# Moving the transposed maxima behind the second branch's queries, and one check of row sums behind the joint, in an attention and feed-forward kernel

## The chip, the cores and the metric

The kernel runs on one core of a Trainium2 chip. The metric is the device time of one execution in microseconds (us), lower is better. PE is TensorE, DVE is VectorE, ACT is ScalarE, POOL is GpSimd and SP is SyncE, which issues most DMAs.

## What is computed

The input x is 4 batches of 2048 tokens of 256 features. It is normalised; then two branches of attention with 8 heads of 16 features work on its first 128 features, the first on them as they are, the second on a smoothed copy (a recurrence with level and trend over the tokens). A feed-forward net follows, and a second, separate net works on the normalised input. Cut to what matters:

```python
xn = layernorm(x)
x1 = layernorm(xh + mha(xh, wq1, ..., bo1), g1, be1)      # xh = xn[:, :, :128]
xs = holt(xn, 0.1, 0.1)
x2 = layernorm(xsh + mha(xsh, wq2, ..., bo2), g2, be2)    # xsh = xs[:, :, :128]
y = concatenate([x1, x2])
attn = layernorm(y + relu(y @ w_ff1.T + b_ff1) @ w_ff2.T + b_ff2, g_ff, be_ff)
out = x + attn + relu(xn @ W1 + b1) @ W2 + b2
```

## The kernel before, in words

Each engine has its own program, written out by hand, and they meet on counting semaphores. For a batch b the order is: a prologue, which prepares keys, queries, values and bounds of both branches; the attention, 16 units of 32 steps in which ACT's exponentials (L783) set the pace; and the nets, which finish the batch. The batches are joined: `middle(b)` runs the attention of b, then the prologue of b+1, then the nets of b. These three stretches between two attentions, at about 546, 1155 and 1767 us of the span, are called the joints; the prologue of the first batch and the end of the last one have an order of their own.

**PSUM slots.** Four slots are used in turn. `FastOrder` numbers the uses of a prologue (`take`); use j stands in slot j mod 4. PE's `free(j)` waits until DVE has counted use j - 4 as read on `work_read`, ACT and DVE wait for use j on `work_made`. In a joint the uses of the second branch are, before the change: keys 15 and 16, transposed maxima of the first branch 17, queries 18 and 19, values 20 and 21, y 22, the way back of the smoothed copy 23 and 24, maxima 25 and 26.

**One projection.** `project(a, which)` on PE (L1492, L1496) makes keys or queries, ACT's `round_part` (L726) writes the rounded half of them as f16 into `p_sb`, DVE's `split` (L1103) the rest. SP's `part_out` (L490) then writes both halves to DRAM, 1024 KB each time, from where they are later loaded into the stacks `k_st` and `q_st` (`fill`, L469).

**The maxima.** DVE's `maxima(a)` (L1120) takes a bound per row from sampled scores; PE's `turn(b, a)` (L1424) transposes them; DVE's `turn(a)` (L1130, L1132) scales and splits them into `negmax_t`; SP's `max_out` (L494) writes them to DRAM; POOL's `next_max` loads them into `q_st` (L475).

**SP's order in a joint** is written out: `part_out` of the first branch's keys and queries, `max_out(b, 0)`, `part_out` of the second branch's keys (called k1 below), `part_out` of its queries (q1), then the load of x4 (L547), twelve fills of the next stacks (L469), `max_out(b, 1)`. Each has a wait ahead of it, so what stands behind a wait waits too:

```python
def prologue(b):
    part_out(b, 0, 0)
    part_out(b, 0, 1)
    ...
    max_out(b, 0)
    part_out(b, 1, 0)
    part_out(b, 1, 1)
```

**The nets** use `p_sb` again, for the hidden layer's halves, so ACT waits in `middle` until all four writes of parts have landed:

```python
    prologue(b + 1, b)
    hold(act, k_out, 16 * 2 * (b + 2) + 16)
    hold(act, q_out, 16 * 2 * (b + 2) + 16)
    nets(b)
```

ACT then writes a block twice (L798, L799), POOL subtracts (L646), ACT may be two blocks ahead of POOL, and PE's second layer (L1708) waits for POOL's blocks. DVE's `nets` begins with `first_y` of the last chunk (statistics L849, L852, a reciprocal root L832 to L843, L858), whose result POOL scales (L626, L628) behind its eighth L646 and L639.

**The check of row sums.** `check_sums` (L930, L932, L934) compares `den` and its reciprocal `rden` with a limit and leaves the least result in a column of `fine`, which is read at the kernel's very end. In a joint it stands behind `state_read()` and ahead of `add_projection` (L945), which waits for PE's output projection (L1313). PE waits for L945 before it goes on to the transposes of the next input (L1436).

Of the kernel before, what the change touches and what calls it, by code (L numbers as in the profile page):

```python
# [57 lines left out]
UNITS2 = 2 * UNITS  # L58
# [25 lines left out]
class Semaphores:  # L84
# [3 lines left out]
    def __init__(self, new):  # L88
        self.x_in = [new(f"x_in_{cc}") for cc in range(CHUNKS)]
        self.xn_ready = new("xn_ready")  # L90
        self.xn_used = new("xn_used")
        self.work_made = new("work_made")
        self.work_read = new("work_read")
        self.state_saved = new("state_saved")
        self.state_made = new("state_made")
        self.first_part = new("first_part")
        self.parts_ready = new("parts_ready")
        self.act_saved = new("act_saved")
        self.k_out = new("k_out")
        self.q_out = new("q_out")  # L100
        self.diag_ready = new("diag_ready")
        self.all_ready = new("all_ready")
        self.negmax_ready = new("negmax_ready")
        self.negmax_parts = new("negmax_parts")
        self.m_out = new("m_out")
        self.stack_in = [new(f"stack_in_{g}") for g in range(GROUPS)]
        self.scores_made = new("scores_made")
        self.exp_done = new("exp_done")
        self.pv_done = new("pv_done")
        self.o_read = new("o_read")  # L110
        self.out_made = new("out_made")
        self.out_read = new("out_read")
        self.nets_in = new("nets_in")
        self.hid_made = new("hid_made")
        self.hid_read = new("hid_read")
        self.net_done = new("net_done")
        self.second_in = new("second_in")
        self.second_ready = new("second_ready")
        self.second_out = new("second_out")
        self.y_ready = new("y_ready")  # L120
        self.yt_made = new("yt_made")
        self.yt_saved = new("yt_saved")
        self.ff_read = new("ff_read")
        self.back_in = new("back_in")
        self.o_ready = new("o_ready")
        self.stored = new("stored")
        self.step = new("dve_steps")
# [65 lines left out]
class FastOrder:  # L193


    def __init__(self, opening):
        self.n, self.act_saves = 0, 0
        if not opening:
            self.state, self.holt = self.take(1), self.take(2)
            self.holt_saved = self.keep(2)  # L200
        self.turn, self.turn_saved = self.take(4), self.keep(4)
        self.k, self.q, self.v, self.max, self.negmax = [self.take(2)], [self.take(2)], [self.take(2)], [self.take(2)], []
        self.v_saved = [self.keep(2)]
        if opening:
            self.state = self.take(1)
            self.negmax.append(self.take(1))
            self.holt = self.take(2)
            self.holt_saved = self.keep(2)
        self.k.append(self.take(2))
        if not opening:  # L210
            self.negmax.append(self.take(1))
        self.q.append(self.take(2))
        self.v.append(self.take(2))
        self.v_saved.append(self.keep(2))
        self.y, self.back = self.take(1), self.take(2)
        self.back_saved = self.keep(2)
        self.max.append(self.take(2))
        self.negmax.append(self.take(1))
        self.uses = self.n
# [10 lines left out]
def build(nc, x, packed, w_ff, w_ffn, out):  # L230
# [8 lines left out]
    with ctx:  # L239
# [71 lines left out]
        def fast_programs():  # L311
# [514 lines left out]
            def vector_program(dve):  # L826
# [102 lines left out]
                def check_sums(b, n):  # L929
                    step(dve.tensor_scalar(den[:, :], den[:, :], SUM_LIMIT, None, ALU.is_le))  # L930
                    step.settle()
                    step(dve.scalar_tensor_tensor(den[:, :], rden[:, :], SUM_LIMIT, den[:, :], ALU.is_le, ALU.mult))  # L932
                    step.settle()
                    step(dve.tensor_reduce(fine[:, ds(CHUNKS2 * b + n // 2, 1)], den[:, :], AX.X, ALU.min))  # L934
                    step.settle()
# [106 lines left out]
                def prologue(b, before=None):  # L1042
# [54 lines left out]
                    def split(a, which, i):  # L1097

                        parts, first = ((k_parts, order.k), (q_parts, order.q))[which]
                        use, lo, hi = first[a] + i, i * SLOT, (i + 1) * SLOT  # L1100
                        n = 4 * (2 * b + a) + 2 * which + i + 1
                        dve.wait_ge(first_part, n)
                        dve.scalar_tensor_tensor(parts[:, 1, lo:hi], slot[use % 4][:, :], bqk[:, 2 * a + which:2 * a + which + 1],  # L1103
                                                 parts[:, 0, lo:hi], ALU.add, ALU.subtract).then_inc(parts_ready, 1)
                        dve.wait_ge(parts_ready, n)
                        dve.sem_inc(work_read, 1)

                    def sample_keys():
                        dve.tensor_tensor(k_diag[:, :, :], k_parts[:, 0:1, 0:S:S // SAMPLE].broadcast_to([P, HEADS, SAMPLE]),
                                          c("own").rearrange("p (h n) -> p h n", n=1).broadcast_to([P, HEADS, SAMPLE]),  # L1110
                                          ALU.mult).then_inc(diag_ready, 1)
# [24 lines left out]
                    if before is not None:  # L1136
                        evict(before, UNITS2 - 1)
                        second_sums()
                        invert(0)
                        local_states()  # L1140
                        invert(1)
                        next_state(2)
                        attended(before, UNITS2 - 1)
                        next_state(3)
                        state_read()
                        check_sums(before, UNITS2 - 1)
                        add_projection(before, UNITS2 - 1)
                        smoothed()
                    turned()
# [19 lines left out]
                        split_smoothed()  # L1169
                    for i in range(2):  # L1170
                        split(1, 0, i)
                    if before is not None:
                        turn(0)
                        dve.sem_inc(work_read, 1)
                    sample_keys()
                    for i in range(2):
                        split(1, 1, i)
                    values(1)
                    if before is not None:
                        low_y(before, 0, slot[order.y % 4])  # L1180
# [64 lines left out]
                def nets(b):  # L1245
                    first_y(b, CHUNKS - 1)
                    for cc in range(CHUNKS):
                        if cc + 1 < CHUNKS:
                            low_y(b, cc + 1, slot[2 + (cc + 1) % 2])
                        finish(b, cc)  # L1250

                def middle(b):
                    attention(b, True)
                    prologue(b + 1, b)
                    nets(b)

                def last(b):
# [50 lines left out]
            def tensor_program(pe):  # L1308
# [117 lines left out]
                def prologue(b, before=None):  # L1426
# [57 lines left out]
                    def project(a, which):  # L1484
                        first = (order.k, order.q)[which][a]
                        high, low = (xs_hi, xs_lo) if a else (xt_hi[:, 0], xt_lo[:, 0])
                        for i in range(2):
                            free(first + i)
                            pe.wait_ge(xs_rounded if a else xt_rounded, 2 * b + i + 1)
                            for k in range(2):  # L1490
                                for part in range(2):
                                    pe.matmul(slot[(first + i) % 4][:, k * CHUNK:(k + 1) * CHUNK], wqk_parts[:, part, 2 * a + which, :],  # L1492
                                              high[:, (2 * i + k) * CHUNK:(2 * i + k + 1) * CHUNK], start=(part == 0), stop=False)
                            pe.wait_ge(xs_split if a else xt_split, 2 * b + i + 1)
                            for k in range(2):
                                mm = pe.matmul(slot[(first + i) % 4][:, k * CHUNK:(k + 1) * CHUNK], wqk_parts[:, 0, 2 * a + which, :],  # L1496
                                               low[:, (2 * i + k) * CHUNK:(2 * i + k + 1) * CHUNK], start=False, stop=True)
                            mm.then_inc(work_made, 1)
# [59 lines left out]
                        carried(3)  # L1558
                    pe.wait_ge(work_read, w0 + order.holt + 2 + 4)
                    project(1, 0)  # L1560
                    if before is not None:
                        turn(b, 0)
                    project(1, 1)
                    values(1)
                    if before is not None:
                        free(order.y)
# [1106 lines left out]
```

## Time and profile before

| | us |
|---|---|
| median of 3 runs | 2486.03 |
| lowest and highest of them | 2483.67, 2487.41 |
| the profiled execution | 2488.85 |
| span of its instructions | 2487.3 |
| busy: PE, ACT, DVE, POOL | 2327.5, 2175.4, 1510.0, 381.1 |
| PE's mean granted clock, as a share of full speed | 0.991 |

All times on the trace are us from the start of the span. "Idle before" is the time an engine stood before an instruction, and behind the arrow stands what ended it. A name such as `DVEq` is an engine's sequencer, which only counts a semaphore. The chain of waits goes back from the last instruction to what released each one.

### The profile page before, as it was taken

The numbers are of one execution on the slowest core, as the hardware profiler recorded it, in microseconds if no ns is written. First come the engines' busy times: TensorE is split into PE (matmuls) and PEld (weight loads), VectorE is DVE, ScalarE is ACT, GpSimd is POOL, SyncE is SP. The second block draws the span as 40 slices with busy tenths as digits, with TensorE's granted clock in tenths as the row PEclk, the third lists the DMA queues.
The fourth block names the chain that finished last, engine by engine and source line by source line (L and its number), as shares of the span: only waits on it lengthen the run. The fifth ranks groups of instructions, "written<-read, shape, count | busy, mean of one in ns | idle before, by whom it ended". The sixth has DMA issues, their size and how long they took to land.

```text
span 2487.3 us, 117958 instructions
## 1 busy us (share of the span) xinstructions
PE 2327.5 (94%) x54593; PEld 1086.4 (44%) x54593; DVE 1510.0 (61%) x3325; ACT 2175.4 (87%) x2427; POOL 381.1 (15%) x375
## 2 busy tenths in 40 slices
PE   6899999999999999999999999999999999999997
PEld 4333333346633333334663333333565333433355
DVE  6355555567745555655874555555677555556577
ACT  5899999976499999996659999999756999999953
POOL 1200110003510020000441002000054000100153
PEclk9999999999999999998999999999999999999999
DMA  8100210005110030000611003000161000300002
GB/s 226 56 21 22 49 42 12 8 7 131 52 45 21 21 63 12 12 8 7 131 52 46 20 21 64 12 12 8 40 114 53 12 12 18 58 12 12 8 14 61
DMA packets 49876, 99.22 MB, mean 40 GB/s; under 512 B 7888, under 2 KB 32464, under 8 KB 48992
## 3 DMA queue, kind: packets, MB, share of 16 engines
q1 hardware_dynamic: 42880, 76.92, 11.2%
q0 software_dynamic: 6496, 14.69, 3.8%
q8 instruction: 428, 7.01, 1.2%
q14 instruction: 72, 0.59, 0.1%
HBM read 57.45 MB, written 34.08 MB: 37 GB/s over the span
## 4 chain that ended last, share of the span: by engine, by line
ACT 64%; PE 21%; issue 8%; DVE 3%; DMA 2%; POOL 1%; SPq 0%; DVEq 0%; ACTq 0%; POOLq 0%
ACT p_sb L783 41%; ACT area L783 21%; PE slot L1708 5%; PE slot L1688 5%; PE slot L1611 4%; PE slot L1593 2%; POOL p_sb L646 1%; DVE p_sb L1103 1%; DMA m_dram<-negmax_t 1%; DMA part_dram<-p_sb 1%; ACT area L798 1%; ACT p_sb L799 1%; PE slot L1480 1%; PE slot L1668 0%; PE slot L1492 0%
## 5 line engine op out<-in xcount | busy, mean ns | idle before, releaser
L783 ACT ACTIVATE p_sb<-slot 128x1024 f32<-128x1024 f32 x1360 | 1305.0, 1080 | 10.7 <-PE slot L1593 10.1
L1593 PE MATMUL slot<-q_st,k_st 50*32 50x512 f16 x16384 | 844.9, 381 | 96.7 <-ACT p_sb L783 51.5
L1611 PE MATMUL slot<-p_sb,v_sb 64*32 64x512 f32 x10880 | 718.5, 589 | 1.2 <-issue 1.1
L783 ACT ACTIVATE area<-slot 128x1024 f32<-128x1024 f32 x688 | 685.8, 1078 | 32.1 <-PE slot L1593 31.6
L1593 PEld LDWEIGHTS slot<-q_st,k_st 50*32 50x32 f16 x16384 | 233.1, 89 | 903.6 <-ACT p_sb L783 582.7
L1611 PE MATMUL slot<-area,v_sb 64*32 64x512 f32 x5504 | 363.9, 590 | 2.6 <-ACT area L783 2.3
L976 DVE SCALAR_TENSOR_TENSOR second<-slot,second 128x256 f32<-128x256 f32 x64 | 27.0, 421 | 412.1 <-PE slot L1409 412.1
L952 DVE TENSOR_REDUCE hid_one<-slot 128x256 f32<-128x512 f32 x256 | 164.8, 686 | 134.1 <-PE slot L1383 129.4
L1611 PEld LDWEIGHTS slot<-p_sb,v_sb 64*32 64x32 f32 x10880 | 193.5, 106 | 46.1 <-issue 4.6
L901 DVE TENSOR_REDUCE o_sb<-slot 128x512 f32<-128x1024 f32 x64 | 78.4, 1225 | 208.6 <-PE slot L1611 208.6
L1708 PE MATMUL slot<-wf_parts,p_sb 128*128 128x256 f16 x1536 | 175.6, 273 | 6.2 <-POOL p_sb L646 6.2
L1688 PE MATMUL slot<-area,wf_parts 128*128 128x512 f16 x768 | 170.4, 382 | 2.4 <-DVE area L1002 2.4
L646 POOL TENSOR_TENSOR p_sb<-area,p_sb 128x512 f16<-128x512 f32 x128 | 149.4, 1168 | 106.4 <-ACT p_sb L799 102.0
L1386 PE MATMUL slot<-xt_parts,w_parts 64*32 64x512 f16 x4096 | 164.5, 377 | 0.2 <-DVE hid_one L952 0.2
L1708 PEld LDWEIGHTS slot<-wf_parts,p_sb 128*128 128x128 f16 x1536 | 148.6, 98 | 32.2 <-POOL p_sb L646 10.6
L626 POOL TENSOR_TENSOR resid<-resid,con 128x1024 f32<-128x1024 f32 x16 | 38.0, 2372 | 806.5 <-DVEq L992 806.5
L1412 PE MATMUL slot<-w_parts,hid_parts 64*32 64x512 f16 x4096 | 160.7, 375 | 0.2 <-issue 0.2
L469 POOL DMA_DIRECT2D k_st<-part_dram x48 | 24.2, 509 | 803.7 <-PE slot L1611 802.9
L798 ACT ACTIVATE area<-slot,bf_grown 128x512 f32<-128x512 f32 x128 | 87.9, 687 | 52.1 <-PE slot L1688 39.9
L1383 PE MATMUL slot<-xt_parts,w_parts 64*32 64x256 f16 x4096 | 131.1, 269 | 0.0
L918 DVE RECIPROCAL rden<-den 128x256 f32<-128x256 f32 x64 | 112.1, 1752 | 5.2
L1688 PEld LDWEIGHTS slot<-area,wf_parts 128*128 128x128 f16 x768 | 74.6, 98 | 91.7 <-DVE area L1002 2.6
(137 smaller groups left out, 2345.9 us busy)
## 6 DMA issues: line engine op xcount, KB each, us to landing
part_dram<-p_sb SPq DMA_DIRECT2D x16, 1024.0 KB, 4.3
xn<-x SPq DMA_DIRECT2D x16, 512.0 KB, 4.1
second<-x SPq DMA_DIRECT2D x32, 256.0 KB, 2.8
ffn_dram<-second SPq DMA_DIRECT2D x32, 256.0 KB, 2.0
area<-ffn_dram SPq DMA_DIRECT2D x16, 512.0 KB, 5.1
out<-area SPq DMA_DIRECT2D x15, 512.0 KB, 3.3
k_st<-part_dram SPq DMA_DIRECT2D x24, 256.0 KB, 11.8
k_st<-part_dram POOLq DMA_DIRECT2D x48, 128.0 KB, 3.8
```

The source lines that it names most:

```text
L646: pool.tensor_tensor(h_lo[:, m, :], h_one[:, m % 2, :], h_hi[:, m, :], ALU.subtract).then_inc(hid_ready, 1)
L783: act.activation(ring[n % RING], slot[n % 2][:, :], ACT.Exp, scale=0.25 / GROW ** 2).then_inc(exp_done, 1)
L798: act.activation(h_one[:, m % 2, :], bank, ACT.Relu, bias=bf_grown[:, m:m + 1])
L918: step(dve.reciprocal(rden[:, cols], den[:, cols]))
L952: dve.tensor_reduce(hid_one[:, z, :], both, AX.X, ALU.add).then_inc(hid2_read, 1)
L1383: mm = pe.matmul(out_[:, 0:HALF_TOK], w1_lo[rows_of(r), f, at:at + ROW], xt_hi[rows_of(r), f, tok], start=False, stop=(phase == 1), skip_g ...
L1386: mm = pe.matmul(out_, w1_hi[rows_of(r), f, at:at + ROW], xt_parts[rows_of(r), :, f, tok], start=(f == 0 and phase == 0), stop=(phase == 1 ...
L1412: mm = pe.matmul(out_, hid_hi[rows_of(r), m, at:at + ROW], w2_parts[rows_of(r), :, m, :], start=(m == 0 and phase == 0), stop=(phase == 1) ...
L1593: mm = pe.matmul(slot[n % 2][ROW * j:ROW * (j + 1), r * CHUNK:(r + 1) * CHUNK], k_st[rows_, pair, at:at + ROW], q_st[rows_, pair, c_ * CHU ...
L1611: mm = pe.matmul(o_banks[ROW * j:ROW * (j + 1), r * CHUNK:(r + 1) * CHUNK], v_flat[rows_of(r), a, kt, at:at + ROW], ring[n % RING][rows_of ...
L1688: mm = pe.matmul(slot[m // 2 % 2][:, (m % 2) * CHUNK:(m % 2 + 1) * CHUNK], w[:, k, m * P:(m + 1) * P], src[:, k * CHUNK:(k + 1) * CHUNK], ...
L1708: mm = pe.matmul(bank[:, t * D:(t + 1) * D], src[:, m, t * P:(t + 1) * P], w[:, m, :], start=(m == 0 and r == 0), stop=(m == HB - 1 and r ...
```

## The change

In a joint, the first branch's transposed maxima are handled behind the second branch's queries: on DVE (`turn(0)` behind the four `split`), on PE (`turn(b, 0)` behind `project(1, 1)`) and in the numbering of the slots (queries 17 and 18, transposed maxima 19). The sequence of SP and POOL isn't changed. The check of row sums of the last unit is done behind the prologue, at the head of DVE's nets, in place of ahead of `add_projection`. The first prologue and the end of the last batch stay as they are.

```diff
@@ class FastOrder
         self.k.append(self.take(2))
+        self.q.append(self.take(2))
         if not opening:
             self.negmax.append(self.take(1))
-        self.q.append(self.take(2))
         self.v.append(self.take(2))
@@ vector_program, prologue
                         next_state(3)
                         state_read()
-                        check_sums(before, UNITS2 - 1)
                         add_projection(before, UNITS2 - 1)
                         smoothed()
@@
                     for i in range(2):
                         split(1, 0, i)
+                    sample_keys()
+                    for i in range(2):
+                        split(1, 1, i)
                     if before is not None:
                         turn(0)
                         dve.sem_inc(work_read, 1)
-                    sample_keys()
-                    for i in range(2):
-                        split(1, 1, i)
                     values(1)
@@ vector_program, middle
                     attention(b, True)
                     prologue(b + 1, b)
+                    check_sums(b, UNITS2 - 1)
                     nets(b)
@@ tensor_program, prologue
                     project(1, 0)
+                    project(1, 1)
                     if before is not None:
                         turn(b, 0)
-                    project(1, 1)
                     values(1)
```

## Rows read from the trace of the kernel before

**Rows 1.** The chain of waits, whole span, shares by engine.

```profile
ACT 64%; PE 21%; issue 8%; DVE 3%; DMA 2%; POOL 1%; SPq 0%; DVEq 0%; ACTq 0%; POOLq 0%
```

**Rows 2.** Chain through the second joint: start us, us, what.

```profile
1158.63 1.76 DVE rden L918
...
1197.46 0.30 DVE negmax_t L1132
...
1197.90 0.37 DVE k_diag L1109
...
1199.61 1.30 DVE p_sb L1103
...
1200.99 5.60 DMA part_dram<-p_sb
...
1218.26 5.74 PE slot L1708 x51
```

**Rows 3.** Chain through the first joint.

```profile
549.86 1.76 DVE rden L918
...
586.75 5.57 DMA part_dram<-p_sb
```

**Rows 4.** Waits: who waited for whom: us in total, times, longest.

```profile
ACT area L798 <- DMA part_dram<-p_sb: 6.8, 3, 2.7
```

**Rows 5.** Timeline of DVE (first line) and SP, second joint: start, us, instruction.

```profile
1197.13 0.29 DVE L1130 TENSOR_SCALAR negmax_t<-slot 128x128 f16<-128x128 f32 x1 [0.22 <-DVE p_sb L1103]
...
1197.84 0.36 SPq L494 DMA_DIRECT2D m_dram<-negmax_t  x1
1198.31 3.04 SPq L490 DMA_DIRECT2D part_dram<-p_sb  x2
1201.54 0.34 SPq L547 DMA_DIRECT2D area<-ffn_dram  x1
```

**Rows 6.** Source L490, landings: k1 (1198 to 1200), then q1 (1200 to 1202).

```profile
DMA to landing us min/median/max: 4.1/4.1/4.1
...
DMA to landing us min/median/max: 5.6/5.6/5.6
```

**Rows 7.** Stretches: us; busy of PE, PEld, DVE, ACT, POOL; clock, DMA share, GB/s.

```profile
1188.00:1190.00 2.00, 1.95 (x26) 1.77 (x25) 1.70 (x3) 1.83 (x3) 0.00 (x0) 1.00 0.96 381
...
1200.00:1202.00 2.00, 2.00 (x20) 2.00 (x19) 0.90 (x1) 1.24 (x3) 1.14 (x2) 1.00 0.95 365
```

**Rows 8.** Timeline, head of the second joint, then of the first.

```profile
1168.14 0.69 DVE L934 TENSOR_REDUCE fine<-den 128x1 f32<-128x512 f32 x1
...
1172.51 0.69 DVE L945 TENSOR_TENSOR resid<-slot,resid 128x512 f32<-128x512 f32 x1 [3.69 <-PE slot L1313]
...
560.10 0.69 DVE L945 TENSOR_TENSOR resid<-slot,resid 128x512 f32<-128x512 f32 x1 [0.96 <-PE slot L1313]
```

**Rows 9.** Timeline of PE, second joint, around the transposed maxima.

```profile
1194.34 0.33 PE L1424 MATMUL slot<-con,negmax 128*128 128x128 f32 x1 [1.50 <-DVE negmax L1120]
...
1197.09 3.77 PE L1505 MATMUL slot<-con,area 128*128 128x128 f32 x32
```

**Rows 10.** Timeline of DVE and POOL, nets of the second joint.

```profile
1210.64 0.29 DVE L1132 SCALAR_TENSOR_TENSOR negmax_t<-slot,negmax_t 128x128 f16<-128x128 f32 x1
...
1218.26 2.27 DVE L839 TENSOR_TENSOR rs<-rs 128x8 f32<-128x8 f32 x1
...
1225.97 1.22 DVE L1002 SCALAR_TENSOR_TENSOR area<-slot,area 128x1024 f16<-128x1024 f32 x1 [2.26 <-ACT area L787]
...
1230.22 2.40 POOL L646 TENSOR_TENSOR p_sb<-area,p_sb 128x512 f16<-128x512 f32 x2 [1.59 <-ACT p_sb L799]
```

**Rows 11.** By line, whole span: the check's middle step.

```profile
L932 DVE SCALAR_TENSOR_TENSOR den<-rden,den 128x512 f32<-128x512 f32 x32 | 23.0, 718 | 1.1
```

**Rows 12.** Heads of second and first joint by stretch, columns as in rows 7.

```profile
1165.00:1170.00 5.00, 5.00 (x14) 2.36 (x12) 2.58 (x5) 1.02 (x1) 0.00 (x0) 0.50 0.00 0
...
554.00:559.00 5.00, 5.00 (x27) 2.72 (x30) 4.60 (x9) 1.02 (x1) 0.00 (x0) 1.00 0.01 2
```

## The prediction, made before the changed kernel ran

> **What bounds the kernel now.** The chain of waits is ACT's for 64% and PE's for 21% [rows 1]: in the attention the exponentials set the pace, and the change touches none of that. It acts in the three joints, so I read the chain there, joint by joint. In the second it runs from DVE's sums through PE and ACT to DVE again, which works without a gap from the first branch's maxima on: second branch's keys, transposed maxima, sample of keys, queries. Then it is one DMA, the write of the queries' parts, q1, from 1200.99 for 5.60 us [rows 2]. The first joint has the same link, 5.57 us [rows 3], and so has the third. The list of waits says the same from ACT's side: its first block of the nets was ended three times, once in each joint, by a write of `p_sb` to DRAM [rows 4]. Behind it ACT and POOL pass blocks to each other, and PE takes up the second layer at 1218.26 [rows 2]. So the question is when the last of four writes of parts lands.
>
> SP's timeline shows what stands ahead of that write: the maxima at 1197.84, k1 0.47 us later, q1 as soon as its data is there (1200.99, the second of the two), x4 at 1201.54 [rows 5]. k1 lands 4.1 us after its issue, at 1202.41, q1 5.6 us after its own, at 1206.59 [rows 6]. Both are 1024 KB.
>
> **DVE's chain.** The work of the transposed maxima stands in it from 1197.13, less a gap of 0.07 that stays, to the sample of keys at 1197.90: 0.84 us [rows 2, 5]. Behind the queries it is out of the way, so the last `split`, which ended at 1200.90, ends at about 1200.06. That is the gain, 0.84 us a joint, if nothing else counts.
>
> **SP's queue.** But SP takes k1 and q1 only behind the maxima, and the change moves those behind q1's data on DVE. Before, L1130 started 0.22 behind the last split of keys, L1132 0.33 behind L1130, and SP issued the maxima 0.38 behind L1132's start (1197.46 to 1197.84) [rows 2, 5]. After: 1200.06 + 0.22 + 0.33 + 0.38 = 1200.99 for the maxima's issue, which is 3.15 later. k1 follows after 0.47, at 1201.46, also 3.15 later although its data lies ready since 1197.13 - 0.22 = 1196.91, and q1 after another 0.47, at 1201.93, 0.94 later than before. So the first write of the two has lost its head start of 2.68 us over the second.
>
> **What the DMA engines make of that.** The two writes carry 2 MB. While the first branch's pair runs, the engines are 96% busy at 381 GB/s, and under k1 and q1 95% busy at 365 [rows 7]; at 381 GB/s 1024 KB take 2.75 us. q1 before landed 4.18 us after k1 (1206.59 less 1202.41), and its engines were never out of work between. I take the same distance: k1 lands at 1201.46 + 4.1 = 1205.56, q1 at 1209.74. That is 3.15 us later than before. Lower bound: 2.75 between the two, if nothing mixes in, so q1 at 1208.31, 1.7 later. Upper bound: x4 (512 KB, 1.4 us at 365 GB/s) is now issued about 0.5 us behind q1 and 0.9 behind k1's issue instead of 3.2, and if it takes a share of the engines ahead of q1's last bytes, as first fills may too, q1 is 3.15 + 1.4 = 4.55 later, and a little more if fills share too. I take 3.15, as x4 stood the same half microsecond behind q1 before and everything is moved as a block. POOL's load of the maxima moves by the same 3.15 and keeps its place beside q1.
>
> **What follows the landing.** ACT starts the nets 3.15 later; ACT and POOL bound each other from there, and PE's second layer waits for POOL's last block, so the link at 1218.26 moves by the same amount. PE is ahead in the first layer by four blocks at most and has nothing to give back. Nothing behind it is tied to a fixed time, so each joint costs 3.15: **+9.45 us for three**.
>
> **PE's and ACT's part.** PE waited 1.50 us for the maxima before it transposed them, and only then went on to the queries [rows 9]. Now it may start the queries about 1.2 us earlier, since use 17 asks for use 13 alone. It gives that back at once: the values (L1505, 1197.09) need keys' use 16 read by DVE at 1196.9 in both versions [rows 9]. The slots behind come free in time: the values' second half, at 1197.09 + 3.77 / 2 = 1199.0, needs DVE's first query split, now done at 1199.61 - 0.1 - 0.84 = 1198.7. The way back needs the transposed maxima, read at 1200.61 + 0.29 + 0.1 = 1201.0, when PE has ended the values (1200.86) and still has y's eight transposes to do. These covers are thin, 0.3 us the thinner. Gone, they would delay PE's first blocks of the nets, which lie ready while ACT waits for the landing. Cost 0.
>
> **The check's removal.** Its last step ends at 1168.83, and DVE then idles 3.69 us for PE's output projection; in the first joint 0.96 [rows 8]. The next work behind that wait starts no earlier without the check. Gain 0; the bounds are 0 and nothing less, since an idle stretch stands behind it in every joint.
>
> **The check's new place.** It costs DVE about 1.95 us: 0.43, 0.72 [rows 11] and 0.69 [rows 8] with their gaps, from 1211.0 on, behind L1132 (1210.64) [rows 10]. `first_y` and later L1002 queue behind it. L1002 idled 2.26 us for ACT, and POOL's first block of the next chunk idled 1.59 [rows 10]; if the nets stood still, 1.95 would eat the one and overrun the other by 0.36. As ACT, PE and POOL move by 3.15, the slack grows to over 4 and the cost is 0. If the landing doesn't move, the check costs up to 0.36 a joint, 1.1 in all.
>
> The port is a doubt. One L839 on 8 elements took 2.27 us beside POOL's work [rows 10], so DVE and POOL do hold each other up here. The Trainium skill (GPSIMD Engine Reference, Specifications) says that GpSimd shares its SBUF interface with VectorE and collides with instructions of two SBUF inputs; L932 is one. The rows show DVE suffering, and I take 0 for POOL; by the rule, POOL would stand for all of L932, 0.72 us [rows 11], 2.2 for three joints. These 2.2 stay in the range's upper end.
>
> **The clock.** The second joint's head ran at 0.50 of the full clock, that is at 1.2 GHz, the first joint's at 2.4 [rows 12]. From the reciprocal to q1's issue the second took 1200.99 - 1158.63 = 42.36, the first 586.75 - 549.86 = 36.89 [rows 2, 3]: 5.47 us for one such fall. The work before it was the same in both. So a fall comes or stays away by small shifts in time, up to 5.5 us either way.
>
> **The sum.** Against the profiled execution: 2488.85 + 9.45 = 2498.3. That execution lies 2.8 above the median of 2486.03, within what the clock makes; the forecast is for the median: 2486.03 + 9.45 = **2495.5**.
>
> **Rivals.**
> - A, the landing stays tied to q1's own issue. If k1 rides along free, q1 lands 5.6 after 1201.93, 0.94 later per joint: +2.8, 2488.8, and up to 2489.9 with the check's 0.36. For it: the issue is only 0.94 later. Against: engines busy to 95% already [rows 7]. 7%.
> - B, faster: q1 lands as k1 did, 4.1 after its issue [rows 6], with k1 riding along free and the load of the maxima out of its way. That is 1201.93 + 4.1 = 1206.03, 0.56 before the old 1206.59: -1.7, 2484.3. It decides from a landing under 4.66 us after q1's issue. It wants some 500 GB/s for the pair, where the rows have 381 at most [rows 7]. 3%, most of it inside the measurement's spread.
> - C, the clock doesn't fall in the second joint: +9.45 - 5.47 against an execution that had the fall, 2492.8; if the median had it too, 2490.0. 10%.
> - D, the clock falls once more, in another joint or in the longer wait of PE at the head of the nets: +14.9, 2501.0. The waits of PE there grow by 3 us. The Trainium skill (TensorE: Matmul & The Clock Gate, HAM oscillation) says that bursts separated by waits for DMA run cold each time; by it the first layer of every joint would be at risk. Against: until ACT starts, PE has the way back, the maxima and four blocks of the first layer to do, and between 1200 and 1202 it ran busy at the full clock [rows 7]. 9%.
> - E, the change does nothing in time: if SP's order did not bind, or another wait than q1's ended last. The waits' list names the write in all three joints [rows 4]. 2%.
> - The forecast: 69%.
>
> **How the numbers follow.** About 0.2% (5 us) is what a measurement can tell. Range 2488.5 to 2501.5: from rival A over the lower bound (3 x 1.7 = 5.1, 2491.1) and C to the upper bound (3 x 4.55 = 13.7, 2499.7) and D. Slower by over 5 us: the forecast, nearly whole, and D, 0.77. Same: A, E, most of B and half of C, 0.20. Faster 0.03.
>
> **What would show it.** In each joint: SP's maxima at the end of DVE's work, k1 and q1 within 0.5 us of each other, k1 some 3 us later relative to the joint; ACT's first L798 ended by the same write, with some 5 us idle in place of 2.1 to 2.7; L1708's restart later by as much; no new wait at L945 and none at DVE's L1002. Wrong would be: q1 landing within 6 us of its issue, ACT's wait shorter than 3 us, or POOL's L646 at more than 1.3 us each while the check runs.

## The result, and the profile after

The changed kernel takes 2496.98 us (median of 17 runs, 2493.14 to 2499.24), the kernel before 2484.46 in the 17 runs beside it (2482.26 to 2493.67). The ratio is 1.0043, 95% interval 1.0036 to 1.005, so +10.7 us (8.9 to 12.4) by the ratio and +12.5 by the medians. The forecast was +9.45 and slower.

The profiled execution has a span of 2494.3 us in place of 2487.3. These two can't be compared by their ends, as the one before had a long fall of PE's clock in its second joint and this one has none there. So the joints are compared one by one, from the start of DVE's first reciprocal, and the first joint is shown.

The chain of waits of the changed kernel through the first joint (start us, us, what); it answers to [rows 2, 3]:

```profile
552.18 1.76 DVE rden L918
...
588.38 0.30 DVE negmax_t L1130
588.68 0.02 issue
588.71 0.30 DVE negmax_t L1132
589.04 0.05 issue
589.09 0.36 SPq L494
...
589.55 0.41 SPq L490
...
590.07 7.24 DMA part_dram<-p_sb
...
597.49 0.07 ACT area L798
...
609.26 5.74 PE slot L1708 x51
```

The transposed maxima are still in the chain, and for a new reason: they no longer stand ahead of the queries' split, they stand ahead of SP. Behind them the chain shows SP's own queue, two issues long, and then a write of 7.24 us where there was one of 5.57. SP's timeline in the same joint, against [rows 5], and the landings of the two writes of parts (source L490, the first answer from 589.0 to 589.8 us, when k1 was issued; the second over both, whose greatest is q1's):

```profile
589.09 0.36 SPq L494 DMA_DIRECT2D m_dram<-negmax_t  x1
589.55 0.92 SPq L490 DMA_DIRECT2D part_dram<-p_sb  x2
590.66 0.86 SPq L547 DMA_DIRECT2D area<-ffn_dram  x1
```

```profile
DMA to landing us min/median/max: 4.1/4.1/4.1
...
DMA to landing us min/median/max: 4.1/5.6/7.2
```

k1 lands at 589.55 + 4.1 = 593.65, q1 at 590.07 + 7.24 = 597.31, 3.66 later. Counted from the reciprocal, the maxima's issue went from 33.75 to 36.91 us, and ACT's first L798 from 42.66 to 45.31. The list of waits (us in total, times, longest), against [rows 4] and, for the second line, [rows 8]:

```profile
ACT area L798 <- DMA part_dram<-p_sb: 14.2, 3, 4.8
...
DVE resid L945 <- PE slot L1313: 11.0, 4, 2.9
```

ACT waits 14.2 us for the three writes where it waited 6.8. L945 waits for PE with or without a check ahead of it; in the first joint the 1.9 us of the check became 1.9 us more of idling.

The check in its new place, DVE's timeline in the first joint:

```profile
599.18 1.09 DVE L930 TENSOR_SCALAR den<-den 128x512 f32<-128x512 f32 x1
600.31 1.53 DVE L932 SCALAR_TENSOR_TENSOR den<-rden,den 128x512 f32<-128x512 f32 x1
601.87 0.69 DVE L934 TENSOR_REDUCE fine<-den 128x1 f32<-128x512 f32 x1
...
616.97 1.22 DVE L1002 SCALAR_TENSOR_TENSOR area<-slot,area 128x1024 f16<-128x1024 f32 x1 [2.26 <-ACT area L787]
```

Beside POOL's work L930 takes 1.09 us (0.43 before) and L932 1.53 (0.69), 3.4 us in all. L1002 nevertheless has the same 2.26 us of idle time ahead of it: the nets moved back as well. (With the check moved alone, in the second experiment, 1.45 us of it are left.)

The third joint shows a loss that SP's queue does not explain. PE's timeline of the changed kernel there, then two stretches of 5 us (columns as in [rows 7]):

```profile
1828.10 0.50 PE L1708 MATMUL slot<-wf_parts,p_sb 128*128 128x256 f16 x3 [0.95 <-POOL p_sb L646]
1829.24 7.41 PE L1708 MATMUL slot<-wf_parts,p_sb 128*128 128x256 f16 x51 [0.64 <-POOL p_sb L646]
```

```profile
1825.00:1830.00 5.00, 2.74 (x20) 1.47 (x18) 4.79 (x7) 2.78 (x5) 4.72 (x5) 0.97 1.05 129
1830.00:1835.00 5.00, 5.00 (x34) 3.87 (x33) 4.47 (x14) 0.00 (x0) 1.67 (x2) 0.69 1.05 123
```

PE was busy for 2.74 of 5 us, waiting for POOL's blocks one after another, and then its clock fell to 1.2 GHz for a part of the next stretch (0.69 on average). The 51 matmuls took 7.41 us, 1.67 more than in the first joint. What PE did ahead of it does not tell the two apart: in the first joint it was busy for 2.73 of 5 us with the same three waits, and its clock stayed at full speed:

```profile
605.00:610.00 5.00, 2.73 (x21) 1.50 (x19) 4.79 (x7) 2.79 (x5) 4.72 (x5) 1.00 1.06 126
```

### The profile page after: what moved, and what is told of

It is laid out like the page before. It is cut to its first block, busy times and chain, and to the rows that moved or that the text cites. A ratio compares the mean times of both kernels' runs of the same rounds, so it can differ in the third digit from the quotient of the medians.

```text
span 2494.3 us, 117958 instructions
## 1 busy us (share of the span) xinstructions
PE 2327.7 (93%) x54593; PEld 1085.1 (44%) x54593; DVE 1512.1 (61%) x3325; ACT 2176.7 (87%) x2427; POOL 382.0 (15%) x375
## 4 chain that ended last, share of the span: by engine, by line
ACT 64%; PE 21%; issue 8%; DVE 3%; DMA 2%; POOL 1%; SPq 0%; DVEq 0%; ACTq 0%; POOLq 0%
ACT p_sb L783 41%; ACT area L783 21%; PE slot L1708 5%; PE slot L1688 5%; PE slot L1611 4%; PE slot L1593 2%; POOL p_sb L646 1%; DMA part_dram<-p_sb 1%; DVE p_sb L1103 1%; ACT area L798 1%; PE slot L1480 1%; ACT p_sb L799 1%; PE slot L1492 1%; PE slot L1505 1%; PE slot L1668 0%
## 5 line engine op out<-in xcount | busy, mean ns | idle before, releaser
L1708 PE MATMUL slot<-wf_parts,p_sb 128*128 128x256 f16 x1536 | 178.6, 274 | 11.2 <-POOL p_sb L646 11.1
L1708 PEld LDWEIGHTS slot<-wf_parts,p_sb 128*128 128x128 f16 x1536 | 148.9, 98 | 39.9 <-POOL p_sb L646 17.8
L798 ACT ACTIVATE area<-slot,bf_grown 128x512 f32<-128x512 f32 x128 | 88.0, 687 | 60.6 <-PE slot L1688 41.5
```

Of the source, the lines that this page charges most:

```text
L798: act.activation(h_one[:, m % 2, :], bank, ACT.Relu, bias=bf_grown[:, m:m + 1])
L1708: mm = pe.matmul(bank[:, t * D:(t + 1) * D], src[:, m, t * P:(t + 1) * P], w[:, m, :], start=(m == 0 and r == 0), stop=(m == HB - 1 and r ...
```

## The experiments

The theory is SP's queue: the maxima went behind the queries on DVE, SP takes k1 only behind the maxima, so k1 lost its head start and q1 lands behind it, a write of its own size. Its rivals are the check at the head of the nets, the order on DVE and PE as such, and writes that ride along free. All times "in the first joint" are from the start of its first reciprocal. Ratios are against the kernel before, run on the same chip, with 95% intervals.

### Each half of the change alone

The first kernel keeps the changed order of maxima and queries and puts the check back:

```diff
                         state_read()
+                        check_sums(before, UNITS2 - 1)
                         add_projection(before, UNITS2 - 1)
...
                     prologue(b + 1, b)
-                    check_sums(b, UNITS2 - 1)
                     nets(b)
```

> The transposed maxima stand behind the queries on DVE and PE, the check of row sums stays where it was before. Queue theory (the loss is the second branch's keys' write, held on SP behind the maxima, so that the queries' write lands one write later): in each joint SP issues maxima, keys' and queries' writes within 1 us, and the queries' write lands 45.1 us after the start of the joint's first reciprocal in place of 42.5 to 43.0; time 1.0035 to 1.0042 of before (+9 to +10.5 us), nearly the whole loss. Check theory (the check at the head of the nets carries a good part of the loss, since it shares a port with POOL there): no more than 1.002 here, and the landing unchanged by its return.

It measured 1.0037 (1.002 to 1.0054). Its chain:

```profile
551.11 1.76 DVE rden L918
...
589.02 7.24 DMA part_dram<-p_sb
...
596.45 0.07 ACT area L798
...
607.97 5.74 PE slot L1708 x51
```

ACT starts at 45.34 us, where the whole change has 45.31. The write is 7.24 us long in both. So the loss is the order's, nearly all of it.

The second kernel is the kernel before with the check moved alone:

```diff
                         state_read()
-                        check_sums(before, UNITS2 - 1)
                         add_projection(before, UNITS2 - 1)
...
                     prologue(b + 1, b)
+                    check_sums(b, UNITS2 - 1)
                     nets(b)
```

> Only the check of row sums is moved to the head of DVE's nets. Queue theory: the queries' write lands where it did before, 42.5 to 43.0 us after the joint's first reciprocal; L945 waits about 1.9 us longer, nothing is won there; L930 and L932 last 1.1 and 1.5 us beside POOL in place of 0.43 and 0.7; time between 0 and +1.5 us (1.0000 to 1.0006). Check theory: +4 us or more (1.0016), with POOL's eight L646 of the first chunk taking clearly longer than 10.1 us.

It measured 0.9999 (0.9984 to 1.0014). ACT starts at 42.82 us (42.66 before), and DVE's timeline shows both ends of the move:

```profile
561.70 0.69 DVE L945 TENSOR_TENSOR resid<-slot,resid 128x512 f32<-128x512 f32 x1 [2.90 <-PE slot L1313]
...
598.52 1.20 DVE L930 TENSOR_SCALAR den<-den 128x512 f32<-128x512 f32 x1
599.75 1.52 DVE L932 SCALAR_TENSOR_TENSOR den<-rden,den 128x512 f32<-128x512 f32 x1
```

From ACT's first block to PE's restart at L1708 it is 11.48 us before, 11.52 with the order alone, 11.77 in the changed kernel and 11.75 here. So the check costs 0.25 to 0.3 us a joint in its new place, some 0.8 us in all, which the times can't tell from nothing. The check theory falls: it asked for 1.0016 or more here.

### SP's order undone, in two ways

The changed kernel, with k1 and q1 ahead of the maxima on SP (the first prologue as it was):

```diff
-                    max_out(b, 0)
+                    if b == 0:
+                        max_out(b, 0)
                     part_out(b, 1, 0)
                     part_out(b, 1, 1)
-                    if b == 0:
-                        max_out(b, 1)
+                    max_out(b, 1 if b == 0 else 0)
```

> The changed kernel with SP's order in a joint changed as well: second branch's keys, its queries, then the maxima (the first prologue keeps its order). Queue theory: the keys' write is issued as soon as split, 3 to 4 us ahead of the queries' write, which is issued 0.84 us earlier in the joint than before the change and lands about 41.3 to 42 us after the first reciprocal; ACT starts the nets 0.8 to 1.3 us earlier than before the change. If POOL's load of the maxima, which now waits for a landing behind both writes, isn't late: 0.9985 to 0.9995 of before. If it is late, POOL's first L646 waits for it instead of for ACT and gives 1 to 2 us a joint back: 0.9995 to 1.0010. Rival (the order on DVE and PE itself costs, not SP's queue): 1.003 or more.

It measured 0.9999 (0.9986 to 1.0013): the loss is gone while DVE's and PE's order is the changed one. The gain that was hoped for (ACT 0.8 to 1.3 us earlier) isn't there either, and the timelines of SP, ACT and POOL say why:

```profile
584.88 3.50 SPq L490 DMA_DIRECT2D part_dram<-p_sb  x2
588.86 0.36 SPq L494 DMA_DIRECT2D m_dram<-negmax_t  x1
...
594.25 0.69 ACT L798 ACTIVATE area<-slot,bf_grown 128x512 f32<-128x512 f32 x1 [1.70 <-PE slot L1688]
...
593.36 1.14 POOL L475 DMA_DIRECT2D q_st<-m_dram  x2 [55.50 <-DMA m_dram<-negmax_t]
595.60 2.39 POOL L646 TENSOR_TENSOR p_sb<-area,p_sb 128x512 f16<-128x512 f32 x2 [1.10 <-ACT p_sb L799]
```

q1, issued at 588.0, landed in 4.3 us, at 592.3. That is 40.3 us into the joint, sooner than the 41.3 to 42 that were expected. ACT's first block was ended no longer by a write but by PE's first block of the nets, at 42.29 us, 0.37 earlier than before the change. In this joint that is all there was to win. POOL's load of the maxima stands 41.40 us into the joint in place of 36.05 (585.91) and still ended 1.10 us ahead of POOL's first block, so the feared delay stayed away, barely.

The second way changes one line less: k1, maxima, q1.

```diff
-                    max_out(b, 0)
-                    part_out(b, 1, 0)
+                    if b:
+                        part_out(b, 1, 0)
+                        max_out(b, 0)
+                    else:
+                        max_out(b, 0)
+                        part_out(b, 1, 0)
                     part_out(b, 1, 1)
```

> The changed kernel with one line of SP's order changed: second branch's keys go out ahead of the maxima, the queries behind them. Queue theory: the keys' write has its head start back, so the queries' write, issued 0.5 us before the time of the changed kernel at most, lands 5 to 5.6 us after its own issue in place of 7.2 and ACT starts 2 to 2.7 us earlier in each joint than in the changed kernel; time 0.9995 to 1.0015 of before. Rival (the maxima in front of the queries' write or DVE's late end are the cost, not the keys' write): 1.003 or more.

It measured 1.0001 (0.9988 to 1.0015). SP issued k1 at 584.68, the maxima at 588.66 and q1 at 589.13, which in this joint is only 0.5 us earlier than in the changed kernel. Its landing, and ACT's first block (line numbers are 4 higher in this kernel):

```profile
DMA to landing us min/median/max: 5.2/5.2/5.2
```

```profile
594.50 0.69 ACT L802 ACTIVATE area<-slot,bf_grown 128x512 f32<-128x512 f32 x1 [2.15 <-DMA part_dram<-p_sb]
```

ACT starts at 42.75 us, 2.56 earlier than in the changed kernel. Of that, 0.5 is q1's issue and 2.0 its shorter landing (5.2 in place of 7.2), now that k1 has a start of 4.4 us over it in place of 0.5. The maxima ahead of q1 are not free: q1 lands 42.6 us into the joint, and with the maxima behind it it did at 40.3. Only 0.46 of these 2.3 us reach ACT (42.75 against 42.29), as PE's block ends its wait at 42.29 at the earliest. They are not the loss that was measured, for the time is that of the kernel before.

### One write more

The changed kernel with k1 written a second time in each joint, to a spare tensor:

```diff
                     max_out(b, 0)
                     part_out(b, 1, 0)
+                    if b:
+                        sp.dma_start(spare_dram.rearrange("i p s -> p i s"), k_parts).then_inc(spare_out, 16)
                     part_out(b, 1, 1)
...
                     hold(act, q_out, 16 * 2 * (b + 2) + 16)
+                    hold(act, spare_out, 16 * (b + 1))
                     nets(b)
```

> The changed kernel with the second branch's keys written twice in each joint, the second time to a spare tensor, ahead of the queries' write: 1 MB more in SP's queue. Queue theory: the queries' write lands 2.7 us later than in the changed kernel in each joint (47.9 us after the first reciprocal), time +8 us over the changed kernel, 1.0070 to 1.0080 of before. Rival (writes side by side ride free, only the time of issue counts): +0.5 us a joint, 1.005 of before.

It measured 1.0075 (1.0056 to 1.0094), inside what the queue theory gave. The time of ACT's first block is 48.24 us, 2.93 later than in the changed kernel, for 1024 KB. With the run before, a megabyte just ahead of q1 has been moved out of the way and another put in, at -2.0 and +2.9 us. Issued that close, writes don't ride free.

It showed more than was asked. PE's timeline in the first joint (line numbers 6 higher) and the stretch around it:

```profile
601.53 6.65 PE L1694 MATMUL slot<-area,wf_parts 128*128 128x512 f16 x24 [3.37 <-ACT p_sb L804]
```

```profile
600.00:605.00 5.00, 3.46 (x10) 1.33 (x11) 4.76 (x22) 4.62 (x8) 3.15 (x3) 0.66 1.07 166
```

The 24 matmuls take 6.65 us where they take 5.34 to 5.36 at the full clock: with ACT 3 us later still, PE's clock fell at the head of the nets in all three joints. These falls cost little: from ACT's first block to PE's restart at the second layer it is 11.50, 11.49 and 12.05 us. So what a fall costs hangs on where it comes; here it came in the first layer, where PE stands ahead of ACT. The check, which is over here before POOL begins, runs at its old speed: 0.43 us for the line that is L930 elsewhere and 0.69 for L932.

### The kernel before, with k1 ahead of the maxima

The same order of SP, k1, maxima, q1, but in the kernel before:

```diff
-                    max_out(b, 0)
-                    part_out(b, 1, 0)
+                    if b:
+                        part_out(b, 1, 0)
+                        max_out(b, 0)
+                    else:
+                        max_out(b, 0)
+                        part_out(b, 1, 0)
```

> The kernel before with one line of SP's order changed: second branch's keys go out ahead of the maxima, not behind them. Queue theory: the keys' write starts 1.3 us earlier, when split; the queries' write is issued when its data is ready, as before, and lands at most 0.5 us earlier, since in the old order the keys' write was just done when it began; the maxima land behind the keys' write, some 2 us later, which POOL doesn't feel. ACT's first block stays within 0.4 us of where it was; time 0.9990 to 1.0005 of before. Rival (any megabyte ahead in the queue costs its whole 2.7 us, head start or not): keys out of the way earlier by 1.3 us a joint would give 0.9984 or less.

It measured 1.0003 (0.9988 to 1.0017). ACT's first block and q1's landing:

```profile
593.17 0.69 ACT L802 ACTIVATE area<-slot,bf_grown 128x512 f32<-128x512 f32 x1 [1.70 <-PE slot L1692]
```

```profile
DMA to landing us min/median/max: 5.0/5.0/5.0
```

From a reciprocal at 550.89, ACT starts at 42.28 us, bound by PE. So this swap, without the change, brings the joint to the same floor, and the time doesn't show it. q1 landed 41.9 us into the joint in place of 42.5, 0.6 sooner and a little more than the 0.5 that I had allowed.

### The best of the change

Order of maxima and queries as changed, check in its old place, SP's order keys, queries, maxima. Against the changed kernel:

```diff
+                        check_sums(before, UNITS2 - 1)
                         add_projection(before, UNITS2 - 1)
...
-                    check_sums(b, UNITS2 - 1)
                     nets(b)
...
-                    max_out(b, 0)
+                    if b == 0:
+                        max_out(b, 0)
                     part_out(b, 1, 0)
                     part_out(b, 1, 1)
-                    if b == 0:
-                        max_out(b, 1)
+                    max_out(b, 1 if b == 0 else 0)
```

> The transposed maxima behind the queries, the check of row sums in its old place, SP's order keys, queries, maxima. Theory: the best that this change can give. The write of the queries no longer ends last; PE's first block of the nets does, some 42.3 us after the joint's first reciprocal, in place of 42.66 for ACT's start before. So no more than 0.4 us a joint are won, 1.1 us in all: 0.9993 to 1.0000 of before. Rival (the write's landing still ends last, so that all 0.84 us of DVE's work and the queue's 0.9 are won): 0.9980 or less.

It measured 1.0001 (0.9986 to 1.0015), and ACT starts at 42.30 us:

```profile
593.98 0.69 ACT L798 ACTIVATE area<-slot,bf_grown 128x512 f32<-128x512 f32 x1 [1.70 <-PE slot L1688]
```

So no version beats the kernel before by anything that can be measured. ACT starts 0.36 us earlier in the first joint and 0.94 in the third, where the write of before was slow (6.14 us). At PE's restart in the second layer 0.17 and 0.78 are left of that. With the second joint, its long fall taken off, some 1.2 us are won of 2484, and the interval is 7 us wide.

### The changed kernel three more times

With landings and nets' heads counted, some 2 us were open. The changed kernel was profiled in three more executions.

> The changed kernel once more, for its profile: how often does PE's clock fall at the head of the nets, where PE now waits longer for ACT's and POOL's first blocks? Clock theory: in about one joint of three, as in the first profile of it (1 of 3), each time the restart of the second layer takes 7.4 us for 51 matmuls in place of 5.74; with 8.8 us from the landings and the nets' heads this makes the measured 10 to 12 us. Rival (it was an accident of one execution): in none of the nine joints of these three runs, and the median's rest is then not explained by it. The landing of the queries' write is the same in all: 45.1 us after the joint's first reciprocal.

> As the run before, a second execution: about one fall of the clock at the head of the nets in three joints by the clock theory, none by the rival; the landing at 45.1 us after the first reciprocal.

> As the two runs before, a third execution: about one fall of the clock at the head of the nets in three joints by the clock theory, none by the rival; the landing at 45.1 us after the first reciprocal.

The falls at the head of the nets were none, two and two in these executions of three joints each. From the chain, the restart in the second joint of each of the three:

```profile
1216.99 5.74 PE slot L1708 x51
```

```profile
1217.99 6.92 PE slot L1708 x51
```

```profile
1218.57 7.41 PE slot L1708 x51
```

With the first profile these are 5 of 12 joints, at 1.1 to 1.7 us each; one in three, at 1.7 each, was expected. The execution without a fall took 2489.16 us at a mean clock of 0.994, those with two took 2493.55 and 2493.02 at 0.992. In the six kernels in which ACT starts by 43.3 us, long falls taken off (the one before, the check alone, and the four with another order on SP), there was none in 18 joints; the order alone had none in its three either, though ACT starts as late there. The writes took 7.18 to 7.27 us in every one of the nine joints. The rival, an accident of one execution, falls; how often falls come in timed runs is an estimate from a few profiles.

## Why the prediction was right, and where its terms were off

**The queue**, the mechanism that carries the forecast, held: SP issues the maxima 3.16 us later (3.15 forecast), k1 0.46 behind and q1 0.5 behind that, and ACT's first block is ended by q1 in all three joints. DVE's chain is shorter by what was forecast: with SP's order undone q1 is issued 36.06 us into the first joint in place of 36.89, 0.83 sooner (0.84 forecast, a number that the times given with it do not yield: 1197.90 - 1197.13 is 0.77 before the gap of 0.07 is taken off). The run with SP's order undone shows that this queue, and not DVE's or PE's order, is the cause.

**The distance between the landings** was taken too long: 4.18 us from [rows 6], measured 3.66. Before, q1 was issued 2.7 us behind k1, here 0.5 behind; why the old distance did not carry over is not shown. Three joints of 3.15 were forecast, and ACT's start moved by 2.65 in the first, 2.14 in the third, whose q1 had been slow before, and 2.65 in the second once the 5.47 us of its clock's fall are taken off the execution before. That makes 7.4 against 9.45.

**The check** was put at 0, on the ground that the nets move by 3.15 us and leave it room, and it cost 0.27 us a joint. POOL's eight blocks of the first chunk took 10.36 us in place of 10.07 in the first joint, and ACT waited 0.30 us for PE once. The Trainium skill (GPSIMD Engine Reference, Specifications) says that GpSimd shares its SBUF interfaces with VectorE and collides with VectorE's instructions in a 2-port perf mode or with two SBUF inputs. The trace agrees that the two engines collide, but DVE paid the most: L932, with two SBUF inputs, went from 0.69 to 1.53 us, and L930, with one, from 0.43 to 1.09. The 0.72 us a joint that the prediction set for POOL was more than twice what the joint lost.

**The removal of the check** gave 0, as said: the idle stretch ahead of L945 grew by its length.

**The clock** was made a rival of 9% (D), as one fall of 5.5 us. In the profiles falls at the head of the nets are small (1.1 to 1.7 us) and frequent (5 of 12), some 2 us an execution. The Trainium skill (TensorE: Matmul & The Clock Gate, HAM oscillation) says that bursts of matmuls between waits for DMA run cold each time. The run with k1 written twice agrees, with a fall in each joint (6.65 us for 24 matmuls in the first), the changed kernel only in part. This should have been a term of the sum, not a rival.

So the sum had three errors that nearly cancelled: 7.4 from the landings (9.45 forecast), 0.8 from the check (0) and some 2 from the clock (0), together 10.2, within the interval of 8.9 to 12.4. That 9.45 came so near is in part luck. The traces show the first two terms in every joint; that the third fills the rest of the timed difference is an estimate. The fastest runs of the two kernels also differ by 10.9 us, where two executions without any fall would differ by 8.3 by the first two terms.

A and B ran against the trace, for a megabyte issued 0.5 us ahead of q1 costs it 2 to 3 us. C turned on the long fall at a joint's head. It came in three of the twelve profiled executions: that of the kernel before, that of the check alone (two joints) and that with k1, maxima, q1; the four of the changed kernel had none. In the timed runs of the kernel before it can't be the rule either: of the 29 timed beside the last three experiments on SP's order, 10 had a mean clock of 0.991 or less and took 2488.4 us or more, the other 19 had 0.993 or more and took 2488.35 or less. Whether the changed kernel meets it less often stays open.

**What I had not asked** is how much there was to win. Had the writes gone as hoped, ACT's start would have moved 0.37 us in the first joint, to where PE's first block ends its wait, and stopped there. In the first joint before, PE began its first block at 590.60 and ACT at 592.52:

```profile
590.60 5.34 PE L1688 MATMUL slot<-area,wf_parts 128*128 128x512 f16 x24
...
592.52 0.69 ACT L798 ACTIVATE area<-slot,bf_grown 128x512 f32<-128x512 f32 x1 [2.08 <-DMA part_dram<-p_sb]
```

Where PE binds, ACT follows that start by 1.55 us (592.70 to 594.25 with SP's order undone). The room under the write was therefore 1.92 - 1.55 = 0.37 us (0.94 in the third joint, worked out the same way), and PE's start stood in the trace of before.

## What to carry to other kernels

Before an operation is moved back on one engine, read the queue that carries its result: everything behind its wait there moves back too, though its own data has long been ready. A DMA issued early is worth the head start of its transfer: with k1 issued 2.7 us ahead q1 landed 5.6 us after its issue, with k1 issued 0.5 us ahead 7.2. And ask how far the next bound lies: in the first joint it was 0.4 us away, less than the 0.84 that the move could free and far less than what it risked.

## What was not expected of the hardware

- A fall of PE's clock can come without a long standstill ahead of it, its waits there being 0.64 to 0.95 us: in the third joint it was busy 2.74 us of 5, and 51 matmuls then took 7.41 us in place of 5.74. The same waits stood ahead of the 51 matmuls in the first joint, at 2.73 us of 5, and there the clock stayed up.
- In the joints a write of 1024 KB landed 4.0 to 6.4 us after its issue when no other had been issued within 2.6 us ahead of it, mostly 4.0 to 5.1. With one issued 0.5 us ahead it took 7.2 to 7.3 in all 15 joints with that order, and with two issued within 1.1 us ahead 9.4 to 9.8.
- DVE's two comparisons on 128 x 512 took 2.6 us beside POOL's subtractions and 1.1 us without, while POOL's eight blocks together became only 0.3 us longer in the first joint.
